# Gathered rows for all 32 tiles, and the gated MLP taken four tiles at a time

## The edit

The dense tiles, their tables in SBUF and all their steps go; all 32 tiles are gathered, in 32 windows of eight segments. Slots that point at the last row or beyond are skipped by the bound of the DMA and share one extra slot, as before. The ring of rows grows from six groups to eight. The MLP is done for four tiles at once: h transposed of four tiles is the moving operand (512 columns), in eight parts of 128 hidden units, spread over the windows; its second product has a PSUM bank of its own and is added to x1 apart from the experts. The results are stored from x1, which now has 12 slots, and `last_row` is loaded behind the MLP's weights.

```diff
-DENSE_TILES = 5
...
+BATCH = 4
...
-    RING = 6
+    RING = 8
     DIAGS = 3
...
+    up_at, down_at = {}, {}
+    for b in range(BATCHES):
+        begin = GROUPS * (BATCH * b + 2) + 2
+        for q in range(PARTS):
+            up_at[begin + (4 * q if b + 1 < BATCHES else 3 * q // 2)] = b, q
+        for t in range(BATCH):
+            down_at[GROUPS * (BATCH * b + 6) + 1 + 2 * t if b + 1 < BATCHES else GROUPS * B - 2 + t] = BATCH * b + t
...
-            sp.dma_start(last_sb[:, :], last_row).then_inc(last_loaded, 16)
-            load(by_at[1])
+            load(1)
             sp.dma_start(wg_sb[:, :, :], wg_t).then_inc(mlp_loaded, 16)
             sp.dma_start(wu_sb[:, :, :], wu_t).then_inc(mlp_loaded, 16)
             sp.dma_start(wd_sb[:, :, :], wd_t).then_inc(mlp_loaded, 16)
...
+            sp.dma_start(last_sb[:, :], last_row).then_inc(last_loaded, 16)
...
-            for c in G:
-                pool.wait_ge(idx_ready, c.i + 1)
+            for c in range(B):
+                pool.wait_ge(idx_ready, c + 1)
                 for g in range(GROUPS):
-                    n = GROUPS * c.i + g
+                    n = GROUPS * c + g
                     need(pool, rows_used, n - RING + 1)
                     hold(pool, pool_held)
                     for j in range(GS):
                         pool.indirect_dma_start(
...
-            def scores(d, k):
-                of, ready, taken, fill = bank_of(k)
-                need(pe, taken, fill["scores", d.i, k])
-                for j in range(XC):
-                    row = P * (XC * k + j)
-                    for kt in range(KT):
-                        made = pe.matmul(of[:, P * j:P * (j + 1)], down_t[:, kt, row:row + P], ht_of(d)[:, kt, :],
-                                         start=(kt == 0), stop=(kt == KT - 1))
-                made.then_inc(ready, 1)
...
+            def mlp_up(b, q):
+                need(pe, a_taken, a_fill["gate", (b, q)])
+                for kt in range(KT):
+                    made = pe.matmul(ps_a[:, :], wg_sb[:, kt, P * q:P * (q + 1)], ht[:, b % 2, kt, :],
+                                     start=(kt == 0), stop=(kt == KT - 1))
+                made.then_inc(a_ready, 1)
+                need(pe, u_taken, PARTS * b + q)
+                for kt in range(KT):
+                    made = pe.matmul(ps_u[:, :], wu_sb[:, kt, P * q:P * (q + 1)], ht[:, b % 2, kt, :],
+                                     start=(kt == 0), stop=(kt == KT - 1))
+                made.then_inc(u_ready, 1)
```

More of the change, by code:

```diff
@@ L20 @@
 MINUS_GUESS = float(0x5F3759DF - (1 << 22) - (1 << 31))
-Tile = namedtuple("Tile", "dense i at begin")
-DENSE_TILES = 5
[L30 to L47, removed]
+BATCH = 4
+NORM_X, PRODUCTS, SUMS, MEANS, VAR, AFFINE, RESIDUAL = range(1, 8)
+NORM_H, TURN, SIMS, TOPS, PAIRS, DECODE, SHARES = 0, 0, 1, 2, 3, 4, 5
+ADD_EXPERTS = 2
 def need(eng, sem, value):
@@ L122, in gated_block @@
[L122 to L173, removed]
@@ L177, in gated_block @@
[L177 to L192, removed]
@@ L193, in gated_block @@
-    assert len(ends) == len(maxima) == B and len(gates) == 2 * B
+    X1S = 12
+    BATCHES = B // BATCH
+    assert GROUPS == PARTS == 8 and B % BATCH == 0
+    up_at, down_at = {}, {}
[5 more added lines that the diff above has]
+            down_at[GROUPS * (BATCH * b + 6) + 1 + 2 * t if b + 1 < BATCHES else GROUPS * B - 2 + t] = BATCH * b + t
@@ L195, in gated_block @@
+    assert len(up_at) == BATCHES * PARTS and len(down_at) == B
+    a_fill = {}
+    for seg in range(GROUPS * B):
+        if seg == 0:
+            a_fill["turn", 0] = len(a_fill)
+        if seg % GROUPS == TURN and seg // GROUPS + 1 < B:
+            a_fill["turn", seg // GROUPS + 1] = len(a_fill)
+        if seg in up_at:
+            a_fill["gate", up_at[seg]] = len(a_fill)
+    assert len(a_fill) == B + BATCHES * PARTS
     with ExitStack() as stack:
@@ L245, in gated_block @@
         sc = sb("sc", [P, 32])
[L247 to L252, removed]
+        top = sb("top", [P, NH2, TOPK])
+        top_ix = sb("top_ix", [P, NH2, TOPK], U16)
         pair_sum = sb("pair_sum", [P, HEADS, TOPK, TOPK])
+        best = sb("best", [P, HEADS, TOPK])
+        best_ix = sb("best_ix", [P, SLOTS], U16)
+        shifted = sb("shifted", [P, HEADS, TOPK])
+        expo = sb("expo", [P, HEADS, TOPK])
         rank = sb("rank", [P, NH2 * TOPK], U16)
@@ L364, in bank_of, with x1_of, ht_of, mlp_part @@
-        def bank_of(k):
-            return ps_sim[k % 2], s_ready[k % 2], s_taken[k % 2], s_fill[k % 2]
-        def mlp_key(n, hf):
-            return ("mlp", n.dense, n.i, hf)
+        m_ready = sem("m_ready")
+        finished = sem("finished")
+        block = stack.enter_context(nc.Block())
+        def x1_of(i):
+            return x1[:, i % X1S, :]
+        def ht_of(i):
+            return ht[:, i // BATCH % 2, :, P * (i % BATCH):P * (i % BATCH + 1)]
+        def mlp_part(b, q):
+            return mlp_m[:, PARTS * (b % 2) + q, :]
@@ L370, in _ @@
         @block.sync
         def _(sp):
-            def load(n):
-                need(sp, xc_used, n.at - 1)
-                sp.dma_start(x_sb[:, n.at % 2, :], x[n.at, :, :]).then_inc(x_loaded[n.at % 2], 16)
-                sp.dma_start(ctx_sb[:, n.at % 2, :], ctx[n.at, :, :]).then_inc(x_loaded[n.at % 2], 16)
-            def store(n):
-                sp.wait_ge(d_finished if n.dense else g_finished, n.i + 1)
-                k = ends[n]
-                sp.dma_start(out[n.at, :, :], o_sb[:, k % 2, :]).then_inc(stored[k % 2], 16)
@@ L403, in _, with load, store @@
-            load(by_at[0])
+            def load(i):
+                need(sp, xc_used, i - 1)
+                sp.dma_start(x_sb[:, i % 2, :], x[i, :, :]).then_inc(x_loaded[i % 2], 16)
+                sp.dma_start(ctx_sb[:, i % 2, :], ctx[i, :, :]).then_inc(x_loaded[i % 2], 16)
+            def store(i):
+                sp.wait_ge(finished, i + 1)
+                sp.dma_start(out[i, :, :], x1_of(i)).then_inc(stored[i % 2], 16)
+            load(0)
             sp.dma_start(attn_sb[:, :, :], attn_w).then_inc(attn_loaded, 16)
@@ L489, in _ @@
             sum_g, mean_g = sc[:, 16:17], sc[:, 17:18]
-            dm, q, half_att2, half_var_x, rs_x = (sc[:, k:k + 1] for k in range(18, 23))
+            dm, q_var, half_att2, half_var_x, rs_x = (sc[:, k:k + 1] for k in range(18, 23))
             scale_x, shift_x = sc[:, 23:24], sc[:, 24:25]
-            def norm_x(n):
-                dve.wait_ge(x_loaded[n.at % 2], 32 * (n.at // 2 + 1))
-                mean, rstd = normed(attn_chain, x_sb[:, n.at % 2, :], 0)
-                need(dve, p_ready, n.at)
-                dve.tensor_scalar(xn[:, :], x_sb[:, n.at % 2, :], mean, rstd, ALU.subtract, ALU.mult).then_inc(xn_ready, 1)
@@ L500, in z_stats, with norm_x @@
-            def z_stats(n):
-                dve.wait_ge(g_copied, n.at + 1)
+            def norm_x(i):
+                dve.wait_ge(x_loaded[i % 2], 32 * (i // 2 + 1))
+                mean, rstd = normed(attn_chain, x_sb[:, i % 2, :], 0)
+                need(dve, p_ready, i)
+                dve.tensor_scalar(xn[:, :], x_sb[:, i % 2, :], mean, rstd, ALU.subtract, ALU.mult).then_inc(xn_ready, 1)
+            def z_stats(i):
+                dve.wait_ge(g_copied, i + 1)
                 attn_chain.did(dve.bn_stats(bn[:, 2, :], ps_gz[:, D:2 * D]))
-                need(dve, x1_ready, n.at)
-                dve.scalar_tensor_tensor(out=y_sb[:, :], in0=ctx_sb[:, n.at % 2, :], scalar=gains[:, 0:1],
-                                         in1=x_sb[:, n.at % 2, :], op0=ALU.mult, op1=ALU.add).then_inc(xc_used, 1)
+                need(dve, x1_ready, i)
+                dve.scalar_tensor_tensor(out=y_sb[:, :], in0=ctx_sb[:, i % 2, :], scalar=gains[:, 0:1],
+                                         in1=x_sb[:, i % 2, :], op0=ALU.mult, op1=ALU.add).then_inc(xc_used, 1)
@@ L545, in residual @@
+            def residual(i):
+                dve.wait_ge(att_ready, i + 1)
+                dve.wait_ge(xc_used, i + 1)
+                if i >= X1S:
+                    dve.wait_ge(stored[i % 2], 16 * ((i - X1S) // 2 + 1))
                 attn_chain.settle()
-                dve.scalar_tensor_tensor(out=x1_of(n), in0=y_sb[:, :], scalar=shift_x,
+                dve.scalar_tensor_tensor(out=x1_of(i), in0=y_sb[:, :], scalar=shift_x,
                                          in1=att_out[:, :], op0=ALU.subtract, op1=ALU.add).then_inc(x1_ready, 1)
-            def norm_h(n):
-                dve.wait_ge(x1_ready, n.at + 1)
-                mean, rstd = normed(ffn_chain, x1_of(n), 1)
-                if n.dense:
-                    dve.tensor_scalar(h_d[:, :], x1_of(n), mean, rstd, ALU.subtract, ALU.mult).then_inc(hd_ready, 1)
-                else:
-                    dve.tensor_scalar(h[:, n.i % 2, :], x1_of(n), mean, rstd, ALU.subtract,
-                                      ALU.mult).then_inc(h_ready, 1)
-                    dve.wait_ge(h_ready, n.i + 1)
```

(273 more changed lines are left out.)

474 lines of the change are left out of this document (78 added, 396 removed).

## The computation

```python
x = x + tanh(g_xattn) * xattn(layernorm(x), ctx, ctx)     # small matmuls and statistics per tile
h = layernorm(x)
...
q = (h @ Wq.T).reshape(b, t, 2, 4, 64)
sim = einsum('pbthn,hkpn->pbthk', q, keys)                # 8 blocks of 128 similarities per row
sx, ix = top_k(sim[0], 8); sy, iy = top_k(sim[1], 8)
all_scores  = sx[..., :, None] + sy[..., None, :]         # 64 pairs per head, 4 heads
all_indices = ix[..., :, None] * 128 + iy[..., None, :]
scores, pk = top_k(all_scores, 8)                         # 32 slots per row
indices = take_along_axis(all_indices, pk)                # beyond 4095: the last row of the tables
down, up = down_embed[indices], up_embed[indices]         # tables of 4096 rows by 256
w = silu(einsum('btd,bthkd->bthk', h, down)) * softmax(scores)
experts = einsum('bthk,bthkd->btd', w, up)
mlp = silu(h @ Wg.T) * (h @ Wu.T) @ Wd.T                  # 256 -> 1024 -> 256
x = x + tanh(g_ffn) * (mlp + experts)
```

## Baseline

| what | value |
|---|---|
| time, median of 3 runs (lowest to highest) | 1324.03 us (1323.59 to 1326.08) |
| the profiled execution: its own time, its span | 1326.88 us, 1325.1 us |
| PE (TensorE matmul) busy | 1145.5 us, 86% of the span |
| PEld (TensorE weight load, overlaps PE) busy | 971.7 us, 73% |
| DVE (VectorE) busy | 1009.4 us, 76% |
| ACT (ScalarE) busy | 563.3 us, 43% |
| POOL (GpSimd) busy | 918.5 us, 69% |
| mean granted TensorE clock | 0.97 of full speed |
| DMA | 101.52 MB, mean 77 GB/s |

### Profiler output for the unedited kernel

The page is one execution under the profiler, slowest core; times in us unless marked ns, Lnnn a source line. Parts: engine busy times, 40 slices in busy tenths (PEclk is TensorE's granted clock), DMA queues, the critical chain, the costliest instruction groups (busy, mean ns, idle before and its releaser), DMA issues. The chain is left out here.

```text
span 1325.1 us, 22839 instructions
## 1 busy us (share of the span) xinstructions
PE 1145.5 (86%) x6360; PEld 971.7 (73%) x6360; DVE 1009.4 (76%) x5131; ACT 563.3 (43%) x1505; POOL 918.5 (69%) x876
## 2 busy tenths in 40 slices
PE   5487878899888889988798998879889987988998
PEld 3376567787776788877677787768778875877887
DVE  5877786778778778878977876887787688877653
ACT  1243344544335354434446433344543434444343
POOL 3777566677766776776677677666767766676774
PEclk9698899999999999999999999999999999999999
DMA  4333132233322222423222232321223332112232
GB/s 163 109 91 93 52 87 57 53 93 95 93 73 52 57 60 74 115 80 84 59 54 54 74 107 78 87 67 50 60 67 97 90 89 62 44 44 56 79 97 67
DMA packets 109727, 101.52 MB, mean 77 GB/s; under 512 B 47596, under 2 KB 84588, under 8 KB 109152
## 3 DMA queue, kind: packets, MB, share of 16 engines
q0 software_dynamic: 69120, 57.72, 17.4%
q1 hardware_dynamic: 40048, 42.21, 10.1%
q10 hardware_dynamic: 432, 0.14, 0.0%
HBM read 264.64 MB, written 4.19 MB: 203 GB/s over the span
## 5 line engine op out<-in xcount | busy, mean ns | idle before, releaser
L454 POOL DMA_INDIRECT rows<-in_table,idx x864 | 905.7, 1048 | 394.2 <-issue 260.6
L1068 PE MATMUL ps_g<-rows,diag 128*128 128x256 f32 x1728 | 425.5, 390 | 55.6 <-ACT diag L885 55.6
L885 ACT ACTIVATE diag<-consts_sb,w 128x128 f32<-128x128 f32 x864 | 275.3, 389 | 414.5 <-DVE w L712 414.4
L1068 PEld LDWEIGHTS ps_g<-rows,diag 128*128 128x128 f32 x1728 | 326.4, 195 | 124.5 <-ACT diag L885 70.3
L702 DVE CUSTOM_DVE_ANT_0 products<-h,rows 128x256 f32<-128x256 f32 x864 | 347.1, 418 | 23.6 <-DMA rows<-in_table,idx 17.9
L1032 PE MATMUL ps_sim<-wk_sb,ht_g 128*128 128x512 f32 x216 | 105.6, 634 | 24.2 <-ACT ht_g L866 12.5
L1044 PE MATMUL ps_u<-ht_g,wu_sb 128*128 128x128 f32 x864 | 111.7, 285 | 15.2 <-DVE mlp_m L720 15.2
L1044 PEld LDWEIGHTS ps_u<-ht_g,wu_sb 128*128 128x128 f32 x864 | 106.5, 201 | 16.2 <-DVE mlp_m L720 16.2
L1044 PE MATMUL ps_a<-ht_g,wg_sb 128*128 128x128 f32 x864 | 107.5, 278 | 0.0
L1044 PEld LDWEIGHTS ps_a<-ht_g,wg_sb 128*128 128x128 f32 x864 | 105.0, 194 | 2.0
L1054 PE MATMUL ps_g<-wd_sb,mlp_m 128*128 128x256 f32 x432 | 102.9, 381 | 0.0
(11 more groups left out here) (139 smaller groups left out, 1387.9 us busy)
## 6 DMA issues: line engine op xcount, KB each, us to landing
up_sb<-in_table SPq DMA_DIRECT2D x48, 512.0 KB
rows<-in_table,idx POOLq DMA_INDIRECT x864
x_sb<-in_x SPq DMA_DIRECT2D x32, 128.0 KB, 2.2
ctx_sb<-in_ctx SPq DMA_DIRECT2D x32, 128.0 KB, 2.9
out_y<-o_sb SPq DMA_DIRECT2D x32, 128.0 KB
wg_sb<-in_wg_t SPq DMA_DIRECT2D x1, 1024.0 KB, 8.4
wu_sb<-in_wu_t SPq DMA_DIRECT2D x1, 1024.0 KB, 10.3
wd_sb<-in_wd_t SPq DMA_DIRECT2D x1, 1024.0 KB, 12.1
```

Of the source, the lines that this page charges most:

```text
L454: pool.indirect_dma_start(rows[:, GS * (n % RING) + j, :], None, table, bass.IndirectOffsetOnAxis(ap=idx[:, c.i % 2, GS * g + j:GS * g + j ...
L885: made = act.activation(diag[:, n % DIAGS, j - 1, :] if j else diag_last[:, :], ident, ACT.Copy, scale=w[:, c.i % 2, GS * g + j:GS * g + j ...
L1068: made = pe.matmul(ps_g[:, 0:D], diag[:, n % DIAGS, j - 1, :] if j else diag_last[:, :], up, start=(s == 0), stop=(s == SLOTS))
```

## Timing with the edit

The edit cost 7.8% of the run time.

The changed kernel takes 1428.19 us (median of 8 runs, 1425.75 to 1429.15) against 1324.43 us of the kernel before in the same session: 1.0779 times as long, 95% interval 1.0767 to 1.079. It is slower by 104 us.

A forecast was written before the change was run, and what follows sets the result against it. The prediction took GpSimd's issue of 1024 gathers as the bound: 36 us to the first gather, 4 us for the last row, 1375 us of gathers with gaps and about 13 us behind them sum to 1428 us, between 1400 and 1454 us.

The forecast's parts named there:

- GpSimd as the limit: Over the whole kernel, GpSimd with 1024 gathers in place of 864 sets the end, at 1428 us; chance of slower 0.96.
- TensorE's busy time: TensorE over the kernel: below about 1070 us, dense products (78.6 and 74.7 us) gone, 79 us of expert products added.
- The price of a gather: On GpSimd, 1.04 us for a gather and 0.303 us for the gap, so 1375 us for 1024 gathers.
- The forecast's low case: With GpSimd's gathers at the shortest common length, 1.00 us, the kernel was to take 1382 us.
- The waits for the ring: GpSimd's waits for TensorE to free rows were to nearly vanish with the larger ring; no separate size given.
- The way to a faster kernel: GpSimd's gap closes when the ring is never full; TensorE sets the end at about 1240 us; chance of faster 0.03.
- The start: Up to the first gather: 36 us, plus 4 us for the last row landing behind the weights.
- The end: Behind the last gather: dots, diagonals, expert products and the end of the MLP, about 13 us as now.
- the three terms: Parts of the span: 36 plus 4 us up to the first gather, 1375 us of gathers, about 13 us behind the last.

## Review

### Why the prediction was right

The forecast was 1428 us between 1400 and 1454 us; 1428.19 us was measured, 7.8% slower. The main cause is the one that was forecast: the five dense tiles had spared GpSimd 160 gathers, and in the changed kernel the issue of 1024 gathers at 1.330 us each, 1362 of 1425.5 us, sets the end. The 160 gathers more are 213 us; 128 us came back, as the other 864 hardly wait any more (about 107 us) and are a little shorter (about 20 us), and the two ends of the span added 16 us.

- **GpSimd as the limit.** Shown from three sides. With 160 of the gathers not issued and all else left in place the span fell by 154 us, to 1271.4 us. With all gathers issued and their rows skipped (0.61 MB moved in place of 69.46) it was 1426.7 us. With 136 us of TensorE's busy time taken away it was 1420.0 us, and the gathers still took 1362 us.
- **The price of a gather.** Forecast 1.04 us and a gap of 0.303 us, so 1375 us for all; measured 1.025 and 0.305 us, so 1362 us. It was read from the busy time and the idle time together: by the busy share alone (69% before, 75% after) GpSimd never looks full. The reason that was given for a gather shorter than the 1.048 us of before, that the dense tiles' VectorE work is gone, is not shown: with 27 gathers a tile and no dense tile it took 1042 ns. The forecast's low case, 1.00 us a gather, adds up to 1387 us with its own ends (40 + 1024 x 1.303 + 13), not to 1382. The Trainium skill, "Perfetto Trace Analysis", section "What 'DMA-bound' means", says that the window of a DMA on the issuing engine is the generation of descriptors and not the movement of data; the run with the rows skipped agrees, 1028 ns a gather against 1025 ns.
- **The waits for the ring.** Forecast to vanish; measured 1.8 us in place of 115.6 us. Whether the ring of eight or TensorE's smaller work did it was not told apart.
- **The way to a faster kernel** was that the gap of 0.30 us closes once the ring is never full, and TensorE sets the end at 1240 us. The gap stayed, 1017 times.
- **TensorE's busy time** was to fall below 1070 us; it was 1108.1 us. The term that failed is the duration of a product: the expert products of one gather were taken at the old 425.5/864 = 0.49 us and took 576.0/1024 = 0.56 us, 72 us more in all, as 369 of 2048 of them ran at the lower clock level, against 57 of 1728 before (634 ns there, 379 ns at the upper one). The dense tiles' one-hot products, 39.0 us that went as well, were left out of the sum, so the miss of the term is larger than that of the total. It set nothing in the stage of the gathers, where TensorE waited for them.
- **The start.** Forecast 40 us, for the last row loaded behind the weights; measured 43.4 us, and for another reason. The memsets that clear the ring held one VectorE instruction for 8.4 us. With them put behind it, the instruction took 0.41 us, the first gather came at 39.1 us and the time was 1424.11 us; only then did the last row's load show, as a wait of 3.6 us.
- **The end.** Forecast 13 us behind the last gather, "as now", though it was 11.7 us in the kernel before; measured 20.3 us. Second products of the last four tiles' MLP stand there between the expert products: with three quarters of them, and half of the MLP's first products, left out it was 15.0 us, so what was left out accounts for 5.3 of the 8.6 us, and the rest was not taken apart. That the sum of the three terms came out so close is partly luck: -13 us in the gathers against +3 us and +7 us at the ends.

The run with 27 gathers a tile in place of 32 also shows the next limit: its chain of waits went through TensorE, VectorE and ScalarE (55%, 25% and 14%) and the span was 1271 us, so a sum of the gathers and the two ends alone, 1213 us, does not hold for that kernel.

### What to carry to other kernels

Price an engine that issues indirect DMAs by start to start, busy time and gap together, and multiply by the count: 75% busy was full here. Work that looks expensive on the busiest engine may be there to spare another engine its issues; before it is removed, sum up the engine that takes it over. And when the bound moves, check the ends of the span as well: they grew by 16 us in this change, 7.2 us up to the first gather and 8.6 us behind the last.

### What the runs showed of the hardware

A gather by indirect DMA held GpSimd for the same time whether it moved 68 KB (69.46 MB in 1024 gathers) or almost nothing: 1025 and 1028 ns, with 0.30 us between two. By estimate the 68 KB are 33 of the 128 rows; more rows in a gather were not run.

A VectorE instruction that takes 0.41 us by itself lasted 8.38 us beside memsets of GpSimd, and ended 0.15 us behind the last of them, at 14.90 us. The Trainium skill, "SBUF — State Buffer", section "SBUF: two separate sides", says that a VectorE operation in a two-port mode and a GpSimd operation lock each other out for a whole instruction. The trace agrees that the VectorE instruction was held; that it was in such a mode no run shows. In the kernel before, the same instruction agrees with a hold for one memset: it ended at 8.20 us, 0.15 us behind the fourth of six (8.05 us).

```profile
1.02 10.67 POOL L443 MEMSET rows<- 128x2048 f32 x6
...
6.91 1.29 DVE L498 TENSOR_SCALAR xn<-x_sb,mv,sc 128x256 f32<-128x256 f32 x1
```

In the changed kernel it was held over the rest of the fourth memset and all four behind it, of 14.01/8 = 1.75 us each, and so it was, for 8.15 to 8.44 us, in the three runs that keep the memsets in their place; why it was not let through between two of them there is open.

TensorE's granted clock fell as its work became thinner. The stretch from 400 to 800 us of the kernel before, of the changed one and of the changed one with less TensorE work (length; busy time of each engine; clock, DMA share, GB/s):

```profile
400.00:800.00 400.00, 358.63 (x2044) 307.37 (x2045) 321.16 (x1638) 182.96 (x484) 284.31 (x272) 0.99 0.27 72
```

```profile
400.00:800.00 400.00, 317.51 (x1087) 221.73 (x1086) 298.39 (x1611) 154.02 (x460) 308.24 (x302) 0.91 0.24 62
```

```profile
400.00:800.00 400.00, 277.34 (x916) 191.33 (x915) 298.13 (x1614) 153.34 (x461) 308.36 (x301) 0.88 0.24 62
```

The means of 0.99, 0.91 and 0.88 lie between the two levels of 1.2 and 2.4 GHz, nearly all of the time at the upper one in the first. TensorE waited for the diagonals 55.6, 219.4 and 349.0 us in the whole spans. Sorted by the clock that the trace grants at its middle, an expert product takes 379 or 380 ns at the upper level and 634 ns at the lower (medians) in each of the three kernels; 57 of 1728, 369 of 2048 and 533 of 2048 fall in the lower, and the mean goes from 390 to 431 and 455 ns. So a part of the TensorE time that is taken away comes back as slower products: the cut products' rows fell by 194 us and the busy time by 136 us. While GpSimd set the pace this moved nothing: the gathers took 1362 us in both.
